# Two-layer attention, gated MLP and mixture of experts on one core: first q a step sooner, routing transposes behind the next gate product, two logit parts in one product

### What does this kernel compute?

```python
x = x + tanh(g_xattn[0]) * L0_xattn(layernorm(x), ctx, ctx)       # 32 q heads, 8 kv heads
x = x + tanh(g_ffn[0])   * L0_ffn(layernorm(x), ...)              # silu(gate) * up, down; 704 hidden
x = x + tanh(g_xattn[1]) * L1_xattn(layernorm(x), ctx, ctx)       # 16 heads, 4 groups; @ Wc.T + bc
x = x + tanh(g_ffn[1])   * L1_ffn(layernorm(x), ...)              # 32 experts of 96
# L1_ffn:
router_logits = x @ gate_w.T
sel_w, sel_e = top_k(router_logits, 8); sel_w = softmax(sel_w)    # -> masked_w (T, 32)
h = silu(x @ w_gate_proj) * (x @ w_up_proj) * masked_w            # per expert
out = einsum('tei,ehi->th', h, w_down_proj)
```

### What does the change do?

Three edits.

1. The end-of-step preparation of a half's first q moves from two steps ahead of its start to three, on POOL (`power`, `q_split`) and on ACT (`layer_norm`): from step 12 to 11 for the first half and from 25 to 24 for the second. The preparation of the second q, the q transposes and `q_copy` stay.
2. The transposes of the routing weights on TensorE move from the end of step 23 (45) to step 24 (46), between its gate product and its up product. ACT's `route_high` moves to behind the tanh of that step. DVE's `route_low` stays.
3. The high and the low part of the router's weights lie side by side in one tile `gws`, and the high part of x meets both in one product of 64 columns; the low part of x meets the high weights in a second, of 32 columns. The logits lie in columns 256 to 511, in two parts, and DVE adds the parts after copying the first.

```diff
-        gwh = sb("gwh", [P, KC, EXPERTS], F32R)
-        gwl = sb("gwl", [P, KC, EXPERTS], F32R)
+        gws = sb("gws", [P, KC, 2, EXPERTS], F32R)
...
# POOL, end of step s
-                if s + 2 in START:
+                if s + 3 in START:
                     pool.wait_ge(bcb_ready, 1)
-                    t = START[s + 2] * HT
+                    t = START[s + 3] * HT
                     power(A[1], t, t + 2)
                     q_split(A[1], t)
...
# ACT, step s
                 gate(s)
                 if s - 1 in ROUTED:
                     route_exp(ROUTED.index(s - 1))
+                if s - 2 in ROUTED:
+                    route_high(ROUTED.index(s - 2))
...
-                if s - 1 in ROUTED:
-                    route_high(ROUTED.index(s - 1))
-                if s + 2 in START:
-                    layer_norm(A[1], START[s + 2] * HT)
+                if s + 3 in START:
+                    layer_norm(A[1], START[s + 3] * HT)
...
# DVE, tick 26 of the first layer
-                    ops.tensor_copy(gwh[:], gw[:]).then_inc(R.gw_split, 1)
+                    ops.tensor_copy(gws[:, :, 0], gw[:]).then_inc(R.gw_split, 1)
                     dve.wait_ge(R.gw_split, 1)
-                    ops.tensor_tensor(gwl[:], gw[:], gwh[:].bitcast(F32), ALU.subtract).then_inc(R.gw_split, 1)
+                    ops.tensor_tensor(gws[:, :, 1], gw[:], gws[:, :, 0].bitcast(F32), ALU.subtract
+                                      ).then_inc(R.gw_split, 1)
...
# DVE, route
-                routing.link(ops.tensor_copy(lg[:], bank[A[1].m_bank(h * HT)][:, 3 * P:4 * P].rearrange(
-                    "p (t e) -> p t e", e=EXPERTS)))
+                parts = bank[A[1].m_bank(h * HT)][:, 2 * P:4 * P].rearrange("p (t r e) -> p t r e", r=2, e=EXPERTS)
+                routing.link(ops.tensor_copy(lg[:], parts[:, :, 0]))
+                routing.link(ops.tensor_tensor(lg[:], parts[:, :, 1], lg[:], ALU.add))
...
# TensorE, logits
-                col = 3 * P + t % HT * EXPERTS
+                col = 2 * P + t % HT * 2 * EXPERTS
                 tok = slice(t * P, (t + 1) * P)
                 for k in range(KC):
-                    for i, (xs, ws) in enumerate(((xh, gwh), (xh, gwl), (xl, gwh))):
-                        done = nc.tensor.matmul(bank[a.m_bank(t)][:, col:col + EXPERTS], xs[:, k, tok], ws[:, k, :],
-                                                start=(k == 0 and i == 0), stop=(k == KC - 1 and i == 2))
+                    nc.tensor.matmul(bank[a.m_bank(t)][:, col:col + 2 * EXPERTS], xh[:, k, tok],
+                                     gws[:, k].rearrange("p r e -> p (r e)"), start=(k == 0), stop=(k == KC - 1),
+                                     skip_group_check=True)
+                    done = nc.tensor.matmul(bank[a.m_bank(t)][:, col:col + EXPERTS], xl[:, k, tok], gws[:, k, 0],
+                                            start=False, stop=(k == KC - 1), skip_group_check=True)
...
# TensorE, step s
                 gate(s)
+                if s - 2 in ROUTED:
+                    route_transposes(ROUTED.index(s - 2))
...
-                if s - 1 in ROUTED:
-                    route_transposes(ROUTED.index(s - 1))
```

### What did one profiled run look like?

The page is one execution under the profiler, slowest core; times in us unless marked ns, Lnnn a source line. Parts: engine busy times, 40 slices in busy tenths (PEclk is TensorE's granted clock), DMA queues, the critical chain, the costliest instruction groups (busy, mean ns, idle before and its releaser), DMA issues.

```text
span 425.1 us, 6927 instructions
## 1 busy us (share of the span) xinstructions
PE 388.3 (91%) x2274; PEld 336.6 (79%) x2274; DVE 302.3 (71%) x610; ACT 221.0 (52%) x441; POOL 174.1 (41%) x201
## 2 busy tenths in 40 slices
PE   4888989989959997789999989999899999999994
PEld 3777979979959887767788878888687888888883
DVE  5799888767757866747777776766867666666664
ACT  3777866646547462544654544455344444444431
POOL 5964322502555022328633434443443444353510
PEclk9998999989999999969999999999999999999998
DMA  5911210110001100122222121223223343323101
GB/s 130 275 46 49 50 46 13 49 43 0 2 0 21 21 12 2 37 76 76 75 76 77 48 74 39 75 76 111 74 76 90 98 131 104 96 91 103 46 0 49
DMA packets 20818, 27.16 MB, mean 64 GB/s; under 512 B 10928, under 2 KB 13616, under 8 KB 20784
## 3 DMA queue, kind: packets, MB, share of 16 engines
q1 hardware_dynamic: 20784, 26.73, 22.1%
HBM read 24.36 MB, written 1.05 MB: 60 GB/s over the span
## 4 chain that ended last, share of the span: by engine, by line
PE 52%; DVE 4%; ACT 1%; issue 1%; DVEq 0%; ACTq 0%
PE bank L1295 15%; PE bank L1297 15%; PE bank L1296 15%; PE bank L1194 1%; PE bank L1175 1%; PE bank L1155 1%; PE bank L1217 1%; PE bank L1382 1%; DVE t_t L1012 1%; DVE h_t L1018 1%; PE bank L1250 1%; DVE t_t L999 0%; PE bank L1372 0%; ACT ot L657 0%; PE bank L1365 0%
## 5 line engine op out<-in xcount | busy, mean ns | idle before, releaser
L559 POOL TENSOR_TENSOR wl<-wraw,wh 128x768 fp32r<-128x768 f32 x48 | 88.7, 1848 | 110.7 <-DVE hl L1023 110.7
L1295 PE MATMUL bank<-xh,wh 128*128 128x512 f32 (+1 forms) x288 | 109.1, 379 | 2.0 <-DVE t_t L999 1.9
L1297 PE MATMUL bank<-xh,wl 128*128 128x512 f32 (+1 forms) x288 | 103.2, 358 | 0.0
L1296 PE MATMUL bank<-xl,wh 128*128 128x512 f32 (+1 forms) x288 | 103.2, 358 | 0.0
L657 ACT ACTIVATE hh<-h_t 128x512 fp32r<-128x512 f32 (+1 forms) x72 | 40.3, 559 | 98.8 <-DVE h_t L1018 80.7
L1295 PEld LDWEIGHTS bank<-xh,wh 128*128 128x128 f32 x288 | 55.2, 192 | 10.2 <-issue 1.7
L1297 PEld LDWEIGHTS bank<-xh,wl 128*128 128x128 f32 x288 | 55.0, 191 | 8.1
L1023 DVE TENSOR_TENSOR hl<-h_t,hh 128x512 fp32r<-128x512 f32 (+1 forms) x72 | 43.5, 604 | 24.8 <-ACT hh L657 24.7
L1296 PEld LDWEIGHTS bank<-xl,wh 128*128 128x128 f32 x288 | 55.3, 192 | 7.0
L999 DVE SCALAR_TENSOR_TENSOR t_t<-s_t,bank 128x512 f32<-128x512 f32 (+1 forms) x72 | 42.9, 595 | 25.0 <-ACT s_t L792 24.4
L1295 PE MATMUL bank<-hh,wh 128*128 128x512 f32 (+1 forms) x144 | 51.7, 359 | 8.1 <-DVE x L1034 5.3
(11 more groups left out here) (107 smaller groups left out, 576.6 us busy)
## 6 DMA issues: line engine op xcount, KB each, us to landing
wraw<-w SPq DMA_DIRECT2D x54, 384.0 KB, 3.1
kbd<-khl SPq DMA_DIRECT2D x80, 8.0 KB
out<-x SPq DMA_DIRECT2D x8, 128.0 KB, 2.4
kbd<-khl SPq DMA_DIRECT2D x40, 16.0 KB
x<-x_in SPq DMA_DIRECT2D x2, 256.0 KB, 3.7
ctx_v<-ctx_in SPq DMA_DIRECT2D x2, 256.0 KB, 6.6
x<-x_in SPq DMA_DIRECT2D x1, 512.0 KB, 5.8
ot<-sel_in SPq DMA_DIRECT2D x1, 512.0 KB, 5.3
```

What stands on the lines that cost most here:

```text
L559: ops.tensor_tensor(wl[:, slot, :], wraw[:, i % WRAW, :], wh[:, slot, :].bitcast(F32), ALU.subtract).then_inc(F.w_split, 1)
L1295: nc.tensor.matmul(o, wh[:, slot, w_sl], rh, start=first, stop=False, skip_group_check=reopened)
L1296: nc.tensor.matmul(o, wh[:, slot, w_sl], rl, start=False, stop=False, skip_group_check=reopened)
L1297: return nc.tensor.matmul(o, wl[:, slot, w_sl], rh, start=False, stop=stop, skip_group_check=reopened)
```

### How long did it take before?

| | us |
|---|---|
| median of three runs | 427.98 |
| lowest, highest | 426.2, 431.46 |
| the profiled execution, whole | 427.21 |
| its span, first to last instruction | 425.1 |
| TensorE busy | 388.3 (91%) |
| VectorE, ScalarE, GpSimd busy | 302.3, 221.0, 174.1 |
| mean granted TensorE clock | 0.981 of full speed |

### Did it help?

Run time went down by 0.86%.

The changed kernel takes **424.45 us** (median of 18 runs, 422.58 to 426.17). The kernel before, run beside it, takes 427.76 us (18 runs, 425.13 to 432.16). The ratio is 0.9914, with an interval of 0.9894 to 0.9934: 3.7 us faster, between 2.8 and 4.5. All ratios here leave out the slow executions, those more than 1.5% above the fastest of their kernel, while the medians are of all runs. The forecast was 424.8, with a range of 421.2 to 429.0.

What follows compares the result with a forecast made beforehand. TensorE, busy for 388.3 of 425.1 us, was taken as the bound. Terms: -1.2 (logits) + 2.0 (q) + 1.2 (clock at q) - 3.1 - 1.3 (routings) = -2.4 us, from 427.2 to 424.8; range 421.2 to 429.0.

Steps and rivals of the forecast that it cites:

- Logits: Router logits: four products replace six, saving 0.2 us per tile over six tiles, 1.2 us in all.
- First q, first half: Steps 11 to 13: ACT's moved layer_norm waits 3.1 us for POOL's nmr, delaying the back transposes; costs 2.0 us.
- The clock there: Around the first q, steps 12 to 14: longer TensorE stalls may lower the clock; 1.2 us lost, half of 2.4.
- the two terms: First half's q move: 2.0 us lost to ACT's wait and 1.2 us to a possible clock fall.
- Routing: Steps 23 to 24 and 45 to 46: later routing transposes wait less; 3.1 us gained in first half, 1.3 in second.
- The second rival: At the first routing the clock falls despite the change, losing 2.4 us: 427.2 us in all; chance 0.13.
- First q, second half: Around steps 24 and 25: the moved q preparation fits into idle time, so nothing is gained or lost.
- The sum: Whole kernel: gains and losses add to -2.4 us, taking 427.2 to 424.8 us.
- come through in full: End of step 11: ACT's whole 3.1 us reaches TensorE and the clock falls, 5.5 us lost in all; chance 0.14.
- hidden: First q, first half: ACT's wait costs nothing and the clock holds, giving 421.6 us; chance 0.15.

Runs made afterwards that it cites:

- the second of logits alone: Repeat, with the same text, of the kernel before with only the logits edit: 425.5 us, ratio 0.9947.
- the last versions: Changed kernel without the q move, three versions: POOL's second split ahead of power (421.45 us); second q's preparation sooner (421.39, repeated 420.82); that plus attention piece later (418.11).
- the first two: Changed kernel without the q move: POOL's second split ahead of power, ratio 0.984; or second q's split, layer_norm, copy and transposes earlier in their step, 0.9853, repeated 0.9805.

### Why was the prediction right, step by step?

**Logits, right in the trace.** Four products take 0.37 us, so 64 columns are paced as 32 are (0.1 each), and six tiles give 1.2 us. In the second half the gain could not be seen at first: the distance from the turning back to the logits of tile 7 is 109.06 us against 109.24. It is there, and something took it back. Timeline of TensorE, steps 32 and 33, after and then before:

```profile
232.20 0.71 PE L1156 MATMUL bank<-kbd,qt 128*128 128x256 f32 x4
...
239.45 0.74 PE L1156 MATMUL bank<-kbd,qt 128*128 128x256 f32 x4 [0.50 <-DMA kbd<-khl]
```

```profile
231.56 0.71 PE L1155 MATMUL bank<-kbd,qt 128*128 128x256 f32 x4
...
238.32 0.74 PE L1155 MATMUL bank<-kbd,qt 128*128 128x256 f32 x4
```

Between these two scores lie 7.25 us in after and 6.76 in before. Where no DMA holds them it is 6.49 (routing alone, 228.50 to 234.99). Of the fourteen profiles the wait shows in four (0.43 to 0.61 us), all of kernels with the new logits, while the others with the new logits (the second of logits alone, the power one step sooner, the last versions) have 6.49 to 6.52 us and no wait. So the new logits do not bring it each time, and with four profiles of the old ones it is not shown whether they make it likelier; what decides when the transfer lands stays open. With 0.76 and 0.27 taken off, the distances are 108.30 and 108.97: 0.67 us gained, where 0.6 was forecast.

**First q, first half, right.** ACT's wait was put at 3.1 us and is 3.12; `gate(13)` was put 3.38 us behind `up(12)` and stands 3.34 behind; `take_out(1)` 4.28 and 4.23; the back transposes 2.0 us later and 1.97. The Trainium skill (TensorE: Matmul & The Clock Gate, section "Architectural detail: the array is 16× 32×32, not 1× 128×128") says that ACT takes its queue strictly in order. The trace agrees: the tanh at 117.98 had its input and started 0.51 us after the `xn` that had waited, not before it. The run with the power one step sooner shows that nothing but `nmr` made the wait.

**The clock there, mis-sized.** The term of 1.2 us was half of the 2.4 us that the fall costs at the routing, on the idea that the longer stalls make a fall likelier. In after the clock did fall: from the q transposes to the routing transposes it is 54.82 us, and 53.45 in the kernel with q in the second half only, where the clock held, so the whole fall cost 1.37 us. In other kernels a fall there cost 1.1 to 2.5 us (turning back to turning back, steps 13 to 19: 42.28 us without the q part, 43.69 with the power one step sooner, against 41.20). But it is no price of the q part alone. In the profiles of the kernels that have ACT's wait (after, q alone, without the logits part) the clock fell there in all three. Of those that have the q wait but not ACT's it fell in three (without the q part, the power one step sooner, one of the two of logits alone) and held in four (before, routing alone, q in the second half only, the other of logits alone). So ACT's stalls may make it likelier, which so few profiles do not show, but kernels without them pay for it too, in some executions and not in others. The mean granted clock points the same way: it is 0.980 over the twelve runs of the q part alone and 0.981 over the runs of before that its ratio rests on. By the ratios the q part costs 1.2 us on the kernel before, 1.6 on the one with routing (0.9935 against 0.9898), 0.8 to 2.8 in after (against 0.9895 and 0.9848): in each case less than the 3.2 us of the two terms and nearer to the 2.0 of the first, though each of these differences is uncertain by some 1.5 to 2.5 us either way.

**Routing, right.** First half: the wait 0.57 us (0.7 forecast), the stall ahead of `down(22)` 1.46 (1.5), 3.20 us gained from the logits to the turning back (3.1). The clock held, and this is the best-founded reading of the study: it fell in step 23 or 24 in all four profiles where the routing was not moved (before, q alone, both of logits alone), and held at 1.00 in every one of the ten where it was. The second rival, a fall there too, did not come. Second half: the transposes at 306.88 without a wait, 1.23 us gained from the logits of tile 7 to the next turning back (1.3); `L1061` took 1.25 us beside POOL's `w_low` at 182.33, and 0.28 alone, as the earlier trace rows had it. The Trainium skill (SBUF — State Buffer, section "Who interferes with whom") says that a DVE instruction with two inputs in SBUF contends with a GpSimd one that reads SBUF. The trace agrees: `L1061` ends at 184.33, 0.15 us behind the end of that `w_low` (184.18).

**First q, second half, right**: `xn` at 190.72 and `q_split` behind it change nothing that TensorE wants: the kernel with this part alone of the q move has the distances of the one without it.

**The sum.** -2.4 us was forecast, and 3.7 (2.8 to 4.5) measured. The difference fits the clock term: with 0 in its place the sum is -3.6. The term that was mis-sized set half a fall's price against a before whose one profile had shown no fall; a price that kernels with and without the q part pay in some executions largely cancels out, as the mean clocks above suggest and no run shows by itself. That the time of 424.8 us came within 0.4 us of the median is in part luck: the sum started from an execution of 427.2, 0.6 us under the median of before beside it (427.76), which offsets part of that term. Of the rivals, ACT's wait did not come through in full (2.0 of 3.12 us did), and it was not hidden either.

### What carries over to other kernels?

An instruction that is moved ahead in an in-order queue is no gain by itself: look which of its inputs is ready last, and count what stands behind it in the queue, for here `nmr`, not ACT's place, was what decided, and a tanh with all its inputs paid for it. Before an early start for one consumer, read for which buffer the wait really is: the q wait was for the second tile's `qs`, and only the versions that made that one sooner shortened it. All three made steps 13 to 19 shorter, by 1.8 to 3.2 us (39.41, 39.06 and 38.01 against 41.20), but in all three profiles of the first two a later fall of the clock took some 1.6 us back. A total can thus hide a gain: compare distances as well as times. A clock that one profile shows at 1.00 behind a long wait is one draw; a price that depends on it is taken from several profiles of the kernel before, or as one that both kernels pay.

### What did the runs show of the hardware?

- The granted clock is not the same from execution to execution of one kernel at the same wait. Behind the q wait of 2.88 to 2.90 us it stayed at 1.00 in four of seven profiles without ACT's wait and fell in three (lowest windows of 4 us: 0.76, 0.50, 0.54); the two profiles of one text (logits alone) differ. A fall there cost 1.1 to 2.5 us, one near 93 us 1.5 us, one near 165 us 1.6 us.
- At the routing, with a stall of 1.12 to 1.45 us, less than 1 us of work and a stall of 1.92 or 1.93 us, the clock fell in all four profiles; with a stall of 1.12 to 1.47 us, 2.4 us of work and a stall of 0.56 to 0.58 us it fell in none of ten.
- A fall can be partly paid by a wait behind it: with 0.50 for 10 us, TensorE waited 1.28 us in place of 2.89 for the same `qs`.
- A 64-column product of this kind starts the next one 0.1 us later, as a 32-column one does: the four of a tile take 0.37 us and the six took 0.59.
- One and the same transfer of the keys held TensorE for 0.4 to 0.6 us in four profiles and not at all in others with the same instructions around it.
